# Relu rows of all 13 blocks in one array, third store buffers, and relu-row stores issued by ScalarE, in a two-layer graph kernel

**Trace summary.** The page is one execution under the profiler, slowest core; times in us unless marked ns, Lnnn a source line. Parts: engine busy times, 40 slices in busy tenths (PEclk is TensorE's granted clock), DMA queues, the critical chain, the costliest instruction groups (busy, mean ns, idle before and its releaser), DMA issues. The chain is left out here.

```text
span 3438.4 us, 79621 instructions
## 1 busy us (share of the span) xinstructions
PE 2899.5 (84%) x26341; PEld 2821.9 (82%) x26341; DVE 2558.9 (74%) x12749; ACT 1187.5 (35%) x3417; POOL 2371.0 (69%) x2461
## 2 busy tenths in 40 slices
PE   3476778888888888888888888789999999999999
PEld 3366668788888788887878788778999999999998
DVE  4444579999999999999999999889544443444443
ACT  3233445555555555555555555422100000000000
POOL 1477777777777777777777777536577773777774
PEclk7788899999999999999999999979999999999999
DMA  5566667777777777777777777633678777777776
GB/s 146 161 156 163 160 162 201 230 209 228 215 220 224 210 234 209 226 210 223 218 217 225 219 225 216 195 119 138 244 286 302 295 285 271 298 289 281 289 288 227
DMA packets 418836, 766.20 MB, mean 223 GB/s; under 512 B 158241, under 2 KB 296561, under 8 KB 408935
## 3 DMA queue, kind: packets, MB, share of 16 engines
q1 hardware_dynamic: 283052, 479.04, 40.6%
q0 software_dynamic: 104128, 267.61, 27.5%
q10 hardware_dynamic: 31248, 14.48, 1.6%
HBM read 602.46 MB, written 178.24 MB: 227 GB/s over the span
## 5 line engine op out<-in xcount | busy, mean ns | idle before, releaser
L851 POOL DMA_INDIRECT rows<-table,idx x1616 | 1559.2, 965 | 492.3 <-issue 472.8
L874 POOL DMA_INDIRECT V<-table,relr x792 | 768.5, 970 | 398.6 <-issue 226.0
L1234 PE MATMUL psA<-V,oh 128*128 128x131 f32 x3232 | 476.6, 292 | 208.0 <-ACT V L1010 206.3
L1234 PEld LDWEIGHTS psA<-V,oh 128*128 128x128 f32 x3232 | 418.5, 199 | 247.4 <-issue 148.6
L1221 PE MATMUL psE<-rows,neg 128*128 128x128 f32 x3232 | 469.0, 289 | 176.9 <-DMA rows<-table,idx 176.4
L1221 PEld LDWEIGHTS psE<-rows,neg 128*128 128x128 f32 x3232 | 405.5, 197 | 197.0 <-DMA rows<-table,idx 195.9
L1010 ACT ACTIVATE V<-rows,V 128x128 f32<-128x128 f32 x1616 | 516.8, 390 | 13.1
L1657 DVE SCALAR_TENSOR_TENSOR psE<-psE,v_w 128x128 f32<-128x128 f32 x1616 | 418.4, 317 | 65.3 <-PE psE L1221 64.2
L1005 ACT ACTIVATE V<-z,b2col 128x4 f32<-128x4 f32 x404 | 121.7, 301 | 917.5 <-DVE psE L1657 894.3
L1217 PE MATMUL psE<-pwin,ohT 128*128 128x128 bf16 x4848 | 348.4, 223 | 16.1 <-DMA pwin<-pwin_d 16.1
L1647 DVE TENSOR_SCALAR oh<-iota_row,relp 128x128 f32<-128x128 f32 x1616 | 346.2, 300 | 0.0
(11 more groups left out here) (203 smaller groups left out, 5108.3 us busy)
## 6 DMA issues: line engine op xcount, KB each, us to landing
A<-s_d SPq DMA_DIRECT2D x36, 3136.0 KB
H<-s_d SPq DMA_DIRECT2D x35, 3136.0 KB
relr<-relr_d SPq DMA_DIRECT2D x202, 256.0 KB
s_d<-A SPq DMA_DIRECT2D x57, 768.0 KB
s_d<-H SPq DMA_DIRECT2D x57, 768.0 KB
rows<-table,idx POOLq DMA_INDIRECT x1616
pwin<-pwin_d SPq DMA_DIRECT2D x202, 96.0 KB
s_d<-A SPq DMA_DIRECT2D x19, 832.0 KB
```

The lines of the kernel that those rows point to most:

```text
L851: pool.indirect_dma_start(out=rows[u][:, j, :], out_offset=None, in_=tables[0], in_offset=bass.IndirectOffsetOnAxis(ap=idx[b][:, h * KU + ...
L874: pool.indirect_dma_start(out=g_slot[u][:, j, :], out_offset=None, in_=tables[n], in_offset=bass.IndirectOffsetOnAxis(ap=e_src[tile_no % 2 ...
L1234: pe.matmul(psA[b][:, 0:AW], oh[b][:, jj, :], V[b][:, jj, 0:AW], start=(jj == 0), stop=False)
```

**Starting point.**

- median of three runs: 3442.3 us
- the profiled execution, its own time / its span: 3440.38 / 3438.4 us
- PE, PEld, DVE, ACT, POOL busy: 84%, 82%, 74%, 35%, 69% of the span
- chain that ended last, largest engines: PE 18%, POOL 10%, issue 4%, DVE 3%, DMA 2%
- mean DMA rate over the span: 223 GB/s

**Computes.**

```python
h = jnp.maximum(_layernorm(x, axis=-1), 0.0)
# first layer
theta = h[dst] - h[src]
w = sigmoid(relu(theta @ W1 + b1) @ W2 + b2)
agg = segment_sum(w * theta, dst)
x = x + agg + indeg * (h @ W4 + b4)
# second: layer norm and relu again, two convolutions over the same
# edges with edge_weight, each with its own layer norm
h = relu(_layernorm(x)); h = relu(LN(gcn(h))); x = x + LN(gcn(h))
```

**Patch.** All 13 blocks of relu rows go to `H` (in reverse order of blocks, so that the edge data kept in the low part of `H` are overwritten last, behind a wait for `base_ready`), and ScalarE issues their stores itself. `tst` and `pw3` have a third copy each, in `stage` and `rows[3]`. SyncE starts the loads of the edges' destinations after the rows of block 1 instead of before all stores, and issues the two halves of the bases' round trip after blocks 5 and 7. GpSimd splits all 13 blocks, the last as well, which VectorE did. The loops of ScalarE, GpSimd and TensorE over blocks are unrolled.

```diff
-        pw3 = [... for b in range(2)]
-        stage_a = [stage, eqm[:, 0:TB, :]]
+        tst_a = [tst[0], tst[1], stage]
+        pw3 = [... for home in (oh[0], oh[1], rows[3])]
+        H_AT = [slice((NB - 1 - i) * TB, (NB - i) * TB) for i in range(NB)]
 # SyncE
-            sp.dma_start(dst_i, two(dst[0:EP])).then_inc(ld_edge, 16)
-            sp.dma_start(nxt_i, ...); sp.dma_start(tail_i ...) x2; sp.dma_start(far_i, ...)
             for b in range(2):
                 load_idx(b)
-            store_h(0, 0)
-            store_h(1, 1)
-            store_pair(0, first=True)
-            store_pair(1)
-            store_pair(2)
-            sp.wait_ge(base_ready, 1)
-            sp.dma_start(base_d ..., basef); sp.dma_start(fits_d ..., fits)
-            sp.wait_ge(base_stored, 32)
-            sp.dma_start(base_all, ...); sp.dma_start(slack[:, 0:GROWS], ...)
-            store_pair(3)
-            sp.wait_ge(rel_made, 1)
-            sp.dma_start(two(relp_d), relp_all); sp.dma_start(two(relr_d), relr_all)
-            store_pair(4)
...
+            for i in range(NB):
+                if i:
+                    store_window_parts(i - 1)
+                store_p(i)
+                if i == 1:
+                    load_ends()              # the five loads of dst
+                if i == 5:
+                    sp.wait_ge(base_ready, 1)
+                    ...                      # base_d, fits_d stored
+                if i == 7:
+                    sp.wait_ge(base_stored, 32)
+                    ...                      # base_all, slack loaded
+                if i == 9:
+                    sp.wait_ge(rel_made, 1)
+                    ...                      # relp_d, relr_d stored
 # GpSimd
-            with pool.Fori(0, NB // 2) as j:
-                split_pair(j)
+            for i in range(NB):
+                pool.wait_ge(s["pres_made"], i + 3)
+                pool.tensor_copy(pw3[i % 3][:, :, F:2 * F], pres[i % 2][:, :, :]).then_inc(s["pool_own"], 1)
+                pool.wait_ge(s["pool_own"], i + 1)
+                pool.tensor_tensor(pw3[i % 3][:, :, 2 * F:3 * F], pres[i % 2][:, :, :], pw3[i % 3][:, :, F:2 * F], ALU.subtract)\
+                    .then_inc(s["pw_made"], 1)
...
+                pool.wait_ge(win_stored[2], 16 * ((NB - 2 + 2) // 3))
 # ScalarE
-                act.wait_ge(s["tr_done"], i + 1)
-                act.wait_ge(h_stored[b], 16 * j + 16)
                 for t in range(TB):
-                    done = act.activation(stage_a[b][:, t, :], tile_of(X, i, t), ACT.Relu, bias=nmr[:, at], scale=rstd[:, at])
+                    done = act.activation(H[:, H_AT[i], :][:, t, :], X[:, i * TB + t, :], ACT.Relu, bias=nmr[:, at], scale=rstd[:, at])
+            def store_h(i):
+                act.wait_ge(s["stage_ready"], i + 1)
+                act.dma_start(rows_of(table0, i)[:, :, F:2 * F], H[:, H_AT[i], :]).then_inc(h_stored, 16)
...
+                    if b < relus:
+                        store_h(i + 2)       # between turned_a and product_a
...
             deviations(2)
-            with act.Fori(3, NH - 1) as j:
+            act.wait_ge(base_ready, 1)
+            for j in range(3, NH - 1):
                 pair_a(j)
 # VectorE
-                    dve.wait_ge(p_stored[b], 16 * j + 16)
-                    dve.tensor_tensor(tst[b][:, :, :], ...)
+                    if i > 2:
+                        dve.wait_ge(p_stored[i % 3], 16 * (i // 3))
+                    dve.tensor_tensor(tst_a[i % 3][:, :, :], ...)
+                    if i > 2:
+                        dve.wait_ge(win_stored[i % 3], 16 * (i // 3))
...
-            dve.tensor_copy(pw3[0][:, :, F:2 * F], pres[0][:, :, :]).then_inc(s["own"], 1)
-            dve.tensor_tensor(pw3[0][:, :, 2 * F:3 * F], pres[0][:, :, :], pw3[0][:, :, F:2 * F], ALU.subtract)
```

More of the change, by code:

```diff
@@ L304, in build_program @@
         pres = [diff, gated]
-        pw3 = [oh[b][:, :, :].rearrange("p a b -> p (a b)").bitcast(BF16)[:, 0:TB * 3 * F]
-               .rearrange("p (t c) -> p t c", t=TB) for b in range(2)]
-        stage_a = [stage, eqm[:, 0:TB, :]]
+        tst_a = [tst[0], tst[1], stage]
+        pw3 = [home[:, :, :].rearrange("p a b -> p (a b)").bitcast(BF16)[:, 0:TB * 3 * F]
+               .rearrange("p (t c) -> p t c", t=TB) for home in (oh[0], oh[1], rows[3])]
+        H_AT = [slice((NB - 1 - i) * TB, (NB - i) * TB) for i in range(NB)]
         hT_a = [hT, eqm[:, TB:2 * TB, :]]
@@ L414, in build_program @@
         nodes = [
-            node_sems("a", "own stage_ready tr_done hT_ready p_mm q_mm pw1_made p_made pres_made q_out pool_own pw_made last_pw_made"),
+            node_sems("a", "own stage_ready tr_done hT_ready p_mm q_mm pw1_made p_made pres_made q_out pool_own pw_made"),
         ]
@@ L438, in build_program @@
         stat, sd, norm, rs = sem("stat"), sem("sd"), sem("norm"), sem("rs")
-        h_stored = [sem("h_stored0"), sem("h_stored1")]
-        p_stored = [sem("p_stored0"), sem("p_stored1")]
-        win_stored = [sem("win_stored0"), sem("win_stored1")]
+        h_stored = sem("h_stored")
+        p_stored = [sem(f"p_stored{b}") for b in range(3)]
+        win_stored = [sem(f"win_stored{b}") for b in range(3)]
         own_general = {1: [sel_made, sel_used, s_out, prep, *s_stored, *s_back, *res_stored[0:2]],
@@ L533, in _ @@
             s = nodes[0]
[L535 to L551, removed]
@@ L553, in _ @@
-            store_h(0, 0)
-            store_h(1, 1)
-            store_pair(0, first=True)
-            store_pair(1)
-            store_pair(2)
-            sp.wait_ge(base_ready, 1)
-            sp.dma_start(base_d.rearrange("(g e) -> g e", e=GPP), basef[:, :]).then_inc(base_stored, 16)
-            sp.dma_start(fits_d.rearrange("(g e) -> g e", e=1), fits[:, :]).then_inc(base_stored, 16)
-            sp.wait_ge(base_stored, 32)
-            sp.dma_start(base_all, base_d.partition_broadcast(P)).then_inc(base_back, 16)
@@ L564, in _ @@
-            sp.dma_start(slack[:, 0:GROWS], fits_d.rearrange("(a g) -> a g", a=1)).then_inc(base_back, 16)
-            store_pair(3)
-            sp.wait_ge(rel_made, 1)
-            sp.dma_start(two(relp_d), relp_all).then_inc(rel_stored, 16)
-            sp.dma_start(two(relr_d), relr_all).then_inc(rel_stored, 16)
-            store_pair(4)
[L570 to L574, removed]
+            uses_of = lambda b: (NB + 2 - b) // 3
@@ new lines, in load_ends @@
+            def load_ends():
+                sp.dma_start(dst_i, two(dst[0:EP])).then_inc(ld_edge, 16)
+                sp.dma_start(nxt_i, two(dst[1:EP + 1])).then_inc(ld_edge, 16)
+                sp.dma_start(tail_i[0:GROWS - 1, :], two(dst[0:EP])[1:GROWS, 0:P]).then_inc(ld_edge, 16)
+                sp.dma_start(tail_i[GROWS - 1:GROWS, :], dst[EP + 1 - P:EP + 1].rearrange("(a e) -> a e", a=1)).then_inc(ld_edge, 16)
+                sp.dma_start(far_i, two(dst[FAR:FAR + FROWS * SP_E])).then_inc(ld_edge, 16)
@@ new lines, in store_p, with store_window_parts @@
+            def store_p(i):
+                sp.wait_ge(s["p_made"], i + 1)
+                sp.dma_start(rows_of(table0, i)[:, :, 0:F], tst_a[i % 3][:, :, :]).then_inc(p_stored[i % 3], 16)
+            def store_window_parts(i):
+                sp.wait_ge(s["pw_made"], i + 1)
+                sp.dma_start(rows_of(pwin_d, i), pw3[i % 3]).then_inc(win_stored[i % 3], 16)
+            for i in range(NB):
[6 more added lines that the diff above has]
+                    sp.wait_ge(base_ready, 1)
+                    sp.dma_start(base_d.rearrange("(g e) -> g e", e=GPP), basef[:, :]).then_inc(base_stored, 16)
+                    sp.dma_start(fits_d.rearrange("(g e) -> g e", e=1), fits[:, :]).then_inc(base_stored, 16)
+                if i == 7:
+                    sp.wait_ge(base_stored, 32)
+                    sp.dma_start(base_all, base_d.partition_broadcast(P)).then_inc(base_back, 16)
+                    sp.dma_start(slack[:, 0:GROWS], fits_d.rearrange("(a g) -> a g", a=1)).then_inc(base_back, 16)
+                if i == 9:
+                    sp.wait_ge(rel_made, 1)
+                    sp.dma_start(two(relp_d), relp_all).then_inc(rel_stored, 16)
+                    sp.dma_start(two(relr_d), relr_all).then_inc(rel_stored, 16)
@@ L575, in _ @@
+            sp.wait_ge(h_stored, 16 * NB)
+            for b in range(3):
+                sp.wait_ge(p_stored[b], 16 * uses_of(b))
             sp.sem_inc(tables_ready[0], 1)
[L576 to L579, removed]
+            store_window_parts(NB - 1)
+            for b in range(3):
+                sp.wait_ge(win_stored[b], 16 * uses_of(b))
@@ L929, in relu_a @@
             def relu_a(j, i, b):
-                act.wait_ge(s["tr_done"], i + 1)
-                act.wait_ge(h_stored[b], 16 * j + 16)
                 for t in range(TB):
-                    at = ds(i * TB + t, 1)
-                    done = act.activation(stage_a[b][:, t, :], tile_of(X, i, t), ACT.Relu, bias=nmr[:, at], scale=rstd[:, at])
```

(40 more changed lines are left out.)

**Predicted.** The prediction took store order to bound the opening: 43.8 us of VectorE's waits would go and 4 us of new waits return, net 40 us, passing whole to the end, giving 3402 us, between 3393 and 3417.

**Outcome.** The kernel now needs 0.66% less time.

The kernel takes 3418.94 us (median of 4 runs, 3415.68 to 3424.21) where the one before takes 3443.01 (4 runs): a ratio of 0.9934, 95% interval 0.9918 to 0.9949. That is 24 us less. The forecast was 3402 us with a range up to 3417, so the direction is right and the gain is 16 to 17 us short. The profiled execution took 3415.68 us, its span is 3413.9 us.

A forecast was written before the change was run, and what follows sets the result against it.

The forecast's parts named there:

- What bounds the opening: store order and buffers: Opening node stage: late relu-row stores and window stores of two buffers make VectorE wait; removing this saves 43.8 us.
- VectorE's three waits that were named: Opening: 20.61 us for TensorE, then 8.81 and 14.38 us for window stores; the change takes all three away.
- The edge loads' new place as a part of the gain: Opening: starting edge loads after the second block helps remove the old VectorE waits, 43.8 us with the other parts.
- The new waits: "a tenth of the old waits, 4 us": Opening: edge loads against block stores, and draining index stores at its end, take back an estimated 4 us.
- The floor of the DMA engines, "0.54 of it, 72 us": Old opening: DMA engines work 0.54 of 132.60 us, 72 us, so the floor allows an opening of some 93 us.
- The saving passes to the end whole: Behind the opening: the 3,305.8 us keep their instructions, so the opening's net 40 us reaches the total time whole.
- The strongest way to the other side: Opening: ScalarE pays 35 us for 13 store issues, VectorE waits 20 us; about 3450 us; slower by over 0.2%: 0.02.

**Why the prediction was right in direction and wrong in size.**

The main cause of the gain: the opening ends 26.7 us sooner (105.94 against 132.62 us), since VectorE's two long waits for stores come to 15.6 us where three came to 43.8, directly or through ScalarE and TensorE. That fewer writers wait for a buffer, not the order of the edge loads, is what did it. With two store buffers instead of three the kernel took 3434.2 us, 15.2 us more than the change, and its opening was 13.6 us longer; with the edge loads put back at the start it took 3419.7 us against the change's 3418.9, a difference within the noise. The other 13.1 us of the opening belong to the remaining parts together. Among them, the wait of 20.61 us at block 1 became 0.24 us, and stayed at 1.01 us or less with two buffers, with the edge loads at the start, and with the relu rows stored by SyncE. What all of these kernels share is the array in which relu rows need no free buffer, so the array is the likely cause; it was not undone alone, nor were the moved round trip of the bases, GpSimd's share of the last block, or the unrolled loops.

- **What bounds the opening: store order and buffers.** Right as far as it went. VectorE's three waits that were named, 20.6, 8.8 and 14.4 us, are gone in that form. Behind the order stood something that was not named: in the kernel before, the first store of relu rows let ScalarE go on only 9.75 us after its issue (33.77 to 43.52 us), where the median of such stores landed in 3.3 us, with loads of 102 rows issued ahead of it.
- **The edge loads' new place as a part of the gain.** Not borne out. Put back at the start, they cost VectorE 3.87 + 0.96 us at block 3 instead of the 5.64 us that they cost at block 4 in their new place.
- **The new waits: "a tenth of the old waits, 4 us".** This is the step that failed. The forecast named both places at which the new order would make VectorE wait, block 4 for the window store of block 1 behind the edge loads and the end of the opening for the index stores, but the size came from no row. They took back 5.64 + 9.94 = 15.6 us, 11.6 more than estimated, out of the 16 that were missing. Of the rest, 2.2 us lie behind the opening and some 2 us in it, not traced.
- **The floor of the DMA engines, "0.54 of it, 72 us".** The forecast took the mean busy share over the old opening as room enough for an opening of 93 us. The average hid what mattered. The loads of edge destinations and the stores of relative indices have 102 rows (two of the loads 101 and 99), and in windows of 5 us beside them the DMA share was 0.38, near 6 of 16 engines (0.375). With these transfers cut into 96 rows and the rest, same bytes and same queue, the share beside the edge loads rose to 1.03, VectorE's waits fell to 0.26, 1.04 and 3.00 us, the opening ended at 93.56 us, and the kernel took 3406.2 us, 12.8 us less than the change. With the index stores alone cut it took 3412.8 us and only the later wait fell, to 3.07 us. So the row count of these transfers held the other stores back. Putting the index stores in ScalarE's queue instead did not help (wait 7.18 us, 3422.8 us), as it would not if both queues run over the same engines. The cut was not tried in the kernel before, so what it gives there is not shown.
- **The Trainium skill, "DMA: Bandwidth & Descriptors", section "Why a DMA increments its semaphore by 16 and not by 1",** says that a DMA takes the largest number of engines up to 16 that divides the size of its slowest dimension, so 96 partitions run on 16 and 100 on 10. By that rule 102 rows run on 6; the traces agree, with 0.38 of the engines' time in windows of 5 us beside the 102-row transfers. They show no single engine, so that it was six is worked out from the share and the rule. That the small stores waited for their part on these six is the likely way and is not shown either; that the row count is the cause is shown by the cuts.
- **The saving passes to the end whole.** Nearly: 26.7 us in the opening became 24.5 us of span. Behind the opening the profile shows 3308.0 us against 3305.8 before, and in the six experiments 3310 to 3316, one profiled execution each, where four executions of the change differ by 8.5 us as a whole. Of the spread, up to 4.2 us lie in the train of 1,616 gathers (2072.1 us before, 2072.4 to 2076.3 in the others). What lengthens that part is open.
- **The strongest way to the other side, ScalarE held up by its issues beside the big loads.** It did not happen: its 13 stores of relu rows took 0.37 to 0.52 us each to issue, never the 2.7 us of an issue at the start. With these stores in SyncE's queue again the opening was only 2.0 us longer.

**What to carry to other kernels.**

When a change removes waits for buffers, ask which large transfer the small stores meet next, and look at the DMA share in that transfer's own window, not over the stage. Here a share of 0.38 with stores standing in line was the sign that the transfer did not use all engines. Look then at the row count of the transfer (102, 101, 99 here) and try it cut into a multiple of 16 and a rest (96 and 6 here) before reordering queues. And undo the parts of a change one by one: of the three that were undone here, the third buffers carried 15 us, the loads' place nothing that the time shows, and the own queue some 2 us of the opening.

**What the runs showed of the hardware that was not expected.**

- A store of 384 KB in SyncE's queue, issued 0.2 us ahead of 1.2 MB of index stores in ScalarE's queue, let VectorE go on only 12.6 us after its issue (86.43 to 99.01 us); in the kernel before, such stores landed in 3.1 us by the median. With the index stores in SyncE's queue instead, the DMA share in 5 us of the wait was 0.38 at 116 GB/s.
- In the same 5 us beside the edge loads, all transfers together moved 124 GB/s with the loads in 102 rows and 262 GB/s with the loads cut into 96 rows and the rest. The issue of a single-row load behind the 102-row loads held SyncE for 11.5 to 12.5 us in seven kernels, and for 0.28 us where they were cut.
